# A factorization-machine tower with attention on one core: odd sets take four of six chunks in three fp32r passes, even sets three

### What does this kernel compute?

```python
e = jnp.stack([tbl_0[ids[:, 0]], ..., tbl_32[ids[:, 32]]], axis=1)      # 1024 x 33 x 128, fp32
row, col = np.triu_indices(33, k=1)
inner = e[:, row] * e[:, col]                                           # 1024 x 528 x 128
fm = relu(einsum('bpd,ad->bpa', inner, attn_W) + attn_b)
scores = einsum('ba,bpa->bp', gnn_feature, fm)
attn = softmax(scores, axis=1)
attn_output = einsum('bp,bpd->bd', attn, inner) * 100.0
h = concatenate([gnn_feature, attn_output, gnn_feature], axis=1)
h = maximum(h @ W_top1 + b_top1, 0.0)
h = maximum(h @ W_top2 + b_top2, 0.0)
y = h @ W_top3
```

### What does the change do?

In sets with an odd number, the third chunk too goes through three fp32r passes: `plain(s)` is 2 there and 3 in even sets. `high` and `low` of an odd set then hold four chunks instead of three, and main_a of an odd set does two plain chunks, waits for `low`, and does the third chunk in three passes. `high` and `low` grow for this, the `emb` ring goes from 14 buffers to 13, and `result` becomes a view of `fm`.

```diff
@@ -36,8 +36,10 @@
     KEPT = FIELDS - 1
     HALF = 2 * PAIRS
     CHUNK = HALF // 3
+    CHUNKS = 6
+    MOST_SPLIT = 4 * CHUNK
     X_RING, SPLIT_RING, FM_RING = 3, 3, 3
-    FIELD_RING, EMB_RING, EMB_SEMS = 12, 14, 4
+    FIELD_RING, EMB_RING, EMB_SEMS = 12, 13, 4
     GATHER_AHEAD = 3
     FINAL_LAG = 10
     SIDE_COPIES = 3
@@ -58,8 +60,8 @@
         last_t = sb("last_t", [P, 2, P])
         fields = sb("fields", [P, FIELD_RING, BROWS, WRAPPED])
         x = sb("x", [P, X_RING, 2 * HALF])
-        high = sb("high", [P, SPLIT_RING, HALF], fp32r)
-        low = sb("low", [P, SPLIT_RING, HALF], fp32r)
+        high = sb("high", [P, SPLIT_RING, MOST_SPLIT], fp32r)
+        low = sb("low", [P, SPLIT_RING, MOST_SPLIT], fp32r)
         fm = sb("fm", [P, FM_RING, 2 * HALF])
         gnn = sb("gnn", [P, BATCH])
         gnn_col = sb("gnn_col", [P, 2, BSETS, GROUPS, TSETS])
@@ -81,10 +83,10 @@
         b2 = sb("b2", [P, HIDDEN2 // P])
         neg_max = sb("neg_max", [P, 2])
         total = sb("total", [P, 3])
-        result = sb("result", [1, BATCH])
 
         x_flat = x[:, :, :].rearrange("p s n -> p (s n)")
         h1 = x_flat[:, 0:4 * BATCH].rearrange("p (m b) -> p m b", m=4)
+        result = fm[0:1, 0, 0:BATCH]
         h2 = x_flat[:, 4 * BATCH:6 * BATCH].rearrange("p (m b) -> p m b", m=2)
 
         main_psum = ctx.enter_context(nc.psum_tensor("main_psum", [P, 6, 512], fp32))
@@ -181,6 +183,16 @@
         def final_banks(n):
 
             return scores_psum[:, :, :] if n % 2 else main_psum[:, 4:6, :]
+
+        def plain(s):
+
+            return 2 if s % 2 else 3
+
+        def split_columns(s):
+            return slice(CHUNK * plain(s), CHUNK * CHUNKS)
+
+        def split_width(s):
+            return CHUNK * (CHUNKS - plain(s))
 
         def wait(eng, semaphore, value):
             if value > 0:
@@ -206,7 +218,7 @@
             sp.dma_start(b1[:, :], b_top1).then_inc(tower_loaded, 16)
             sp.dma_start(b2[:, :], b_top2).then_inc(tower_loaded, 16)
             sp.wait_ge(layer_copied, len(TOWER_JOBS))
-            sp.dma_start(out.rearrange("b o -> o b"), result[:, :]).then_inc(stored, 16)
+            sp.dma_start(out.rearrange("b o -> o b"), result).then_inc(stored, 16)
             sp.wait_ge(stored, 16)
 
         @block.gpsimd
@@ -327,8 +339,10 @@
                 dve.wait_ge(high_made, s + 1)
                 if s >= SPLIT_RING:
                     dve.wait_ge(main_done, 2 * (s - SPLIT_RING) + 2)
-                nc.vector.tensor_tensor(low[:, s % SPLIT_RING, :], x[:, s % X_RING, HALF:2 * HALF],
-                                        high[:, s % SPLIT_RING, :].bitcast(fp32), ALU.subtract).then_inc(low_made, 1)
+                width = split_width(s)
+                nc.vector.tensor_tensor(low[:, s % SPLIT_RING, 0:width], x[:, s % X_RING, split_columns(s)],
+                                        high[:, s % SPLIT_RING, 0:width].bitcast(fp32), ALU.subtract).then_inc(
+                                            low_made, 1)
 
             def final(n, banks):
                 dve.wait_ge(final_filled, n + 1)
@@ -450,8 +464,8 @@
                 act.wait_ge(product_ready, s + 1)
                 if s >= SPLIT_RING:
                     act.wait_ge(main_done, 2 * (s - SPLIT_RING) + 2)
-                nc.scalar.activation(high[:, s % SPLIT_RING, :], x[:, s % X_RING, HALF:2 * HALF], ACT.Copy).then_inc(
-                    high_made, 1)
+                nc.scalar.activation(high[:, s % SPLIT_RING, 0:split_width(s)], x[:, s % X_RING, split_columns(s)],
+                                     ACT.Copy).then_inc(high_made, 1)
 
             def copy_side(m):
                 n, at = side_block(m), slot("S", m)
@@ -488,7 +502,7 @@
                 width = cols.stop - cols.start
                 act.wait_ge(layer_filled, job + 1)
                 if layer == 2:
-                    nc.scalar.activation(result[0:1, cols], main_psum[0:1, job % TOWER_BANKS, 0:width],
+                    nc.scalar.activation(result[:, cols], main_psum[0:1, job % TOWER_BANKS, 0:width],
                                          ACT.Copy).then_inc(layer_copied, 1)
                 else:
                     to, bias = ((h1, b1), (h2, b2))[layer]
@@ -540,13 +554,24 @@
                 if side_final(i) is not None:
                     pe.wait_ge(final_multiplied, side_final(i) + 1)
 
+            def passes(s, c, to):
+                cols = slice(CHUNK * (c - plain(s)), CHUNK * (c - plain(s) + 1))
+                h, l = high[:, s % SPLIT_RING, cols], low[:, s % SPLIT_RING, cols]
+                nc.tensor.matmul(to, attn_w_high[:, :], h, start=True, stop=False)
+                nc.tensor.matmul(to, attn_w_low[:, :], h, start=False, stop=False)
+                return nc.tensor.matmul(to, attn_w_high[:, :], l, start=False, stop=True)
+
             def main_a(s):
                 free_slot(turn_of["A", s])
                 pe.wait_ge(product_ready, s + 1)
                 at = slot("A", s)
-                for c in range(3):
+                for c in range(plain(s)):
                     last = nc.tensor.matmul(main_psum[:, at + c, 0:CHUNK], attn_w[:, :],
                                             x[:, s % X_RING, CHUNK * c:CHUNK * (c + 1)], start=True, stop=True)
+                if plain(s) < 3:
+                    pe.wait_ge(low_made, s + 1)
+                for c in range(plain(s), 3):
+                    last = passes(s, c, main_psum[:, at + c, 0:CHUNK])
                 last.then_inc(main_done, 1)
 
             def main_b(s):
@@ -558,12 +583,7 @@
                 pe.wait_ge(low_made, s + 1)
                 at = slot("B", s)
                 for c in range(3):
-                    cols = slice(CHUNK * c, CHUNK * (c + 1))
-                    h, l = high[:, s % SPLIT_RING, cols], low[:, s % SPLIT_RING, cols]
-                    to = main_psum[:, at + c, 0:CHUNK]
-                    nc.tensor.matmul(to, attn_w_high[:, :], h, start=True, stop=False)
-                    nc.tensor.matmul(to, attn_w_low[:, :], h, start=False, stop=False)
-                    last = nc.tensor.matmul(to, attn_w_high[:, :], l, start=False, stop=True)
+                    last = passes(s, 3 + c, main_psum[:, at + c, 0:CHUNK])
                 last.then_inc(main_done, 1)
 
             def score(s):
```

### Where does the old version spend its time?

One profiled execution on the slowest core, in us unless ns is written; L12 is line 12 of the kernel. 1 busy time (PEld: TensorE's weight loads), 2 busy tenths in 40 slices (PEclk: granted clock), 3 DMA queues, 4 the chain that ended last, 5 costly groups with the idle time before them and its releaser, 6 DMA issues.

```text
span 1293.1 us, 21899 instructions
## 1 busy us (share of the span) xinstructions
PE 1246.0 (96%) x8820; PEld 878.7 (68%) x8820; DVE 1061.4 (82%) x725; ACT 904.2 (70%) x1007; POOL 655.6 (51%) x432
## 2 busy tenths in 40 slices
PE   4999999999999999999999999999999999999998
PEld 2666666777667776777667677677766777677765
DVE  5877788888988889888898889988898888988843
ACT  4777776777777777777767777677777777777752
POOL 7845448345475446744475533944546544651010
PEclk9999999999999999999999999999999999999999
DMA  3100000000000000000000000000000000000000
GB/s 92 28 18 15 15 13 18 13 15 17 9 20 18 14 13 11 22 13 17 17 11 18 15 13 15 15 15 15 17 10 17 17 13 13 10 21 6 1 1 1
DMA packets 10628, 20.76 MB, mean 16 GB/s; under 512 B 5025, under 2 KB 5793, under 8 KB 10530
## 3 DMA queue, kind: packets, MB, share of 16 engines
q0 software_dynamic: 8448, 17.32, 5.2%
q1 hardware_dynamic: 2082, 2.05, 0.5%
HBM read 19.34 MB, written 0.00 MB: 15 GB/s over the span
## 4 chain that ended last, share of the span: by engine, by line
PE 83%; DVE 7%; issue 5%; ACT 3%; DMA 1%; POOL 1%; POOLq 0%; DVEq 0%; SPq 0%; ACTq 0%
PE main_psum L548 32%; PE scores_psum L579 16%; PE main_psum L564 10%; PE main_psum L566 9%; PE main_psum L565 9%; PE main_psum L591 4%; DVE x L323 4%; DVE low L330 3%; PE main_psum L605 2%; ACT fm L445 2%; PE main_psum L650 2%; ACT weights L482 1%; POOL diag L261 0%; DMA emb<-table,index 0%; DVE neg_max L355 0%
## 5 line engine op out<-in xcount | busy, mean ns | idle before, releaser
L445 ACT ACTIVATE fm<-main_psum,attn_bias 128x1056 f32<-128x1056 f32 x512 | 582.7, 1141 | 313.4 <-PE main_psum L566 209.7
L323 DVE TENSOR_TENSOR x<-fields 128x2112 f32<-128x2112 f32 x256 | 616.5, 2413 | 158.4 <-PE main_psum L548 152.9
L216 POOL DMA_INDIRECT emb<-table,index x256 | 488.8, 1909 | 69.5 <-issue 61.1
L548 PE MATMUL main_psum<-x,attn_w 128*128 128x352 f32 x1536 | 508.6, 467 | 10.4 <-ACT fm L445 7.6
L548 PEld LDWEIGHTS main_psum<-x,attn_w 128*128 128x128 f32 x1536 | 279.2, 190 | 130.4 <-ACT fm L445 10.6
L330 DVE TENSOR_TENSOR low<-x,high 128x1056 fp32r<-128x1056 f32 x256 | 336.3, 1353 | 4.2 <-ACT high L453 4.2
L564 PE MATMUL main_psum<-high,attn_w_high 128*128 128x352 f32 x768 | 292.2, 381 | 21.5 <-DVE low L330 19.6
L453 ACT ACTIVATE high<-x 128x1056 fp32r<-128x1056 f32 x256 | 275.7, 1077 | 22.9 <-DVE x L323 22.9
L579 PE MATMUL scores_psum<-fm,gnn_col 128*32 128x264 f32 x4096 | 254.4, 389 | 0.0
L566 PE MATMUL main_psum<-low,attn_w_high 128*128 128x352 f32 x768 | 250.2, 326 | 0.0
L565 PE MATMUL main_psum<-high,attn_w_low 128*128 128x352 f32 x768 | 249.6, 325 | 0.0
(11 more groups left out here) (52 smaller groups left out, 303.5 us busy)
## 6 DMA issues: line engine op xcount, KB each, us to landing
emb<-table,index POOLq DMA_INDIRECT x256, 3.6
w<-w_top SPq DMA_DIRECT2D x1, 768.0 KB
gnn<-gnn_t SPq DMA_DIRECT2D x1, 512.0 KB, 3.7
w<-w_top SPq DMA_DIRECT2D x1, 512.0 KB
ids_raw<-ids_cols SPq DMA_DIRECT2D x1, 132.0 KB, 2.1
last_emb<-table,index POOLq DMA_INDIRECT x8, 4.5
attn_w<-attn_w_t SPq DMA_DIRECT2D x1, 64.0 KB, 2.0
base<-table_base SPq DMA_DIRECT2D x1, 1.0 KB, 1.9
```

Of the source, the lines that this page charges most:

```text
L216: nc.gpsimd.indirect_dma_start(out=emb[:, n % EMB_RING, v, :], out_offset=None, in_=table, in_offset=bass.IndirectOffsetOnAxis(ap=index[:, ...
L323: nc.vector.tensor_tensor(x[:, s % X_RING, :].rearrange("p (g k i) -> p g k i", g=GROUPS, k=SHIFTS), left, right, ALU.mult).then_inc(produ ...
L445: nc.scalar.activation(fm[:, s % FM_RING, HALF * part:HALF * (part + 1)].rearrange("p (c n) -> p c n", c=3), main_psum[:, at:at + 3, 0:CHU ...
L548: last = nc.tensor.matmul(main_psum[:, at + c, 0:CHUNK], attn_w[:, :], x[:, s % X_RING, CHUNK * c:CHUNK * (c + 1)], start=True, stop=True)
```

### What were the times without the change?

| what | value |
|---|---|
| time, median of 3 runs (lowest, highest) | 1294.67 us (1294.04, 1294.91) |
| the profiled execution: its time, its span | 1294.92 us, 1293.1 us |
| granted TensorE clock, mean | 0.997 of full speed |
| TensorE matmul busy | 1246.0 us, 96% |
| VectorE busy | 1061.4 us, 82% |
| ScalarE busy | 904.2 us, 70% |
| GpSimd busy | 655.6 us, 51% |
| main_b's matmuls (line 564) waiting for `low` | 19.6 us in 16 waits, the longest 2.8 us |
| one gather: GpSimd's instruction, issue to landing | 1909 ns mean, 3.6 us median |

### What did the forecast say?

TensorE, busy 96% of the span, was taken to bound the kernel. 13 us saved in odd sets, less about 8 given back behind the softmaxes, gave 1290 us, range 1281 to 1302.

### Faster or slower?

The kernel needs nearly the same time, 0.46% more.

The changed kernel takes 1300.05 us (median; 1296.25 to 1303.55) against 1294.52 before: a ratio of 1.0046, 95% interval 1.0029 to 1.0062, so it is about 0.5% slower: little, but the interval is clear of 1. The profiled execution spans 1301.8 us, 8.7 more than the one of before. It took 1303.55 us, the longest of the seven runs of the changed kernel and 3.5 us above their median, so what is read from it is somewhat too large.

What follows compares the result with a forecast made beforehand.

Steps and rivals of the forecast that it cites:

- The saving: TensorE, main_a and main_b of odd sets: about 0.10 us saved per set, 13 us for all 128.
- The slack for `low`: Ordinary pairs: `low` is wanted one chunk earlier, slack shrinks from 1.5 to 0.5 us, TensorE does not wait.
- What is given back behind the softmaxes: Behind seven softmaxes: 1 to 2 us lost per tile, 9 in sum, about 8 after overlap with existing waits.
- both mechanisms: Behind softmaxes: longer, earlier-wanted remainders make waits for `low` grow; fewer `emb` buffers put the `diag` fill 9 to 11 us later.
- The way to the other side: Late `low` and late `diag` each cost 2 to 3 us behind every softmax, 25 against 13: 1305 us; slower 0.28.
- The split's part of it: VectorE: a third more `high` and `low` in odd sets, 0.4 us per pair; waits for `low` behind softmaxes should grow.
- The ring's part: GpSimd: fill waits for fourth-block gathers to land, 9 to 11 us later, ending about when its first reader is due.

Runs made afterwards that it cites:

- The split alone: The changed kernel with the `emb` ring back at 14 buffers, the third block of `w1` loaded into a free part of `fm`: 1296.86 us against 1294.08.

### Why was the prediction wrong?

- **The main cause.** The saving in ordinary pairs is real, 11.5 us in the profiled execution, but the seven stretches behind the softmaxes, four pairs of sets each, grew from 287.4 to 304.5 us in sum, and the start by 3.2 us. That execution is the longest of seven, 3.5 us above the median. In these stretches TensorE does not set the pace: it waits for VectorE's `low` (the remainder that an fp32r pass needs) and, after the change, for GpSimd's `diag` (the softmax weights, filled in behind each softmax). Two parts of the change each lengthen them, and each was run by itself. The smaller `emb` ring alone, 14 buffers to 13, made the kernel before slower by 18 us (1312.13 against 1294.08). The split alone, with the ring at 14, took 1296.86 against 1294.08: its whole saving was used up.

- **The saving.** The prediction read 0.10 us per odd set, 13 us for all 128, from the start-to-start times of the passes. It measured about 0.12 us per pair in the 98 ordinary ones (919.0 to 907.4 us). The size was right; that all of it lies on TensorE's path was not, for the 28 pairs in the stretches, where TensorE waits, gave nothing that can be seen. The slack for `low` was right too: no ordinary pair shows a new wait of TensorE.

- **What is given back behind the softmaxes: the step that failed.** It was put at 1 to 2 us per tile, 9 us in sum, with some 8 left after overlap with the waits that were there. It measured 2.4 us per stretch, 17.0 us. The prediction saw both mechanisms there, and put too small a price on each: the split alone lengthened the stretches by 11.2 us (287.4 to 298.6) and the ring alone by 16.5 (to 303.9), each more than the 9 for both. Nor did the waits that were there take anything up: in the stretches TensorE waited for `low` about 16 us before and after, and 10 us for `diag` came on top. The clock and the start, which lost 3.2 us, stood in the sum at nothing. That the time lies within the forecast range all the same is due to the range's width: some 5 us of gain were forecast and 5.5 us were lost. The way to the other side that the prediction named, late `low` and late `diag`, is the one that the kernel took.

- **The split's part of it.** A longer odd remainder was priced as 0.4 us of VectorE per pair. With only the longer `high` and `low` put into the kernel before, and TensorE working as before, the time rose from 1294.44 to 1310.16 us, and a softmax stretch with a full clock from 40.6 to 42.05 us. From the end of one softmax to the end of the fill VectorE has hardly any idle time (0.25 us of 15.7 before), so the additions of four pairs pile up: two longer remainders ahead, a product and a pair of remainders that lose 0.3 us each beside the fill, and one more longer remainder, 1.5 us in sum. That TensorE wants `low` one chunk earlier comes on top: a stretch took 42.4 to 42.5 us with the whole split, 0.4 more than with the longer work alone, although its four pairs could have saved 0.5. Even with the fill cut, the second of the four pairs took 10.25 us with the split and 10.07 without; with the longer work alone, under the whole fill, it took 10.06. What VectorE's and ScalarE's longer work each cost was not run apart; the 1.5 us are read from VectorE's instructions.

- **The fill is what makes VectorE late.** With GpSimd's fill cut to one column of 32 from the second tile on, the split was 9.5 us faster than the kernel before with the same cut (1265.52 against 1275.01), and a stretch took about 37.8 us with it and 37.9 without. With the fill, a remainder of 1.25 us takes 3.1 to 3.2, about one remainder and one of GpSimd's copies, which take 2.0 us when VectorE is idle at the end of the program and 3.1 in the stretch. The Trainium skill ("SBUF — State Buffer", section "Who interferes with whom") says that a VectorE instruction with two SBUF inputs contends with a GpSimd instruction that reads SBUF, one holding off the other; both remainder and copy here are such instructions, and the trace agrees.

- **The ring's part.** The prediction had the chain right: the gathers of a tile's block 4 (counted from 0) now wait for the side step that also releases the fill, and the fill, behind their landing, came 9 us later (about 655.2 to 664.5 us), as forecast. It had the fill end "about when" its first reader is due; TensorE in fact waited 1.0 to 2.3 us for it in six of seven stretches, 10 us in sum. With the changed kernel's fill put ahead of those gathers, at 13 buffers, these waits were gone and the time was 1297.12 us, level with the 1296.86 of 14 buffers: in the changed kernel the ring costs through the late fill alone, some 3 us of the median.

- **The clock, a term left out.** In the stretch behind the fourth softmax TensorE waited 1.95 us for `low` and 2.28 for `diag` within 7 us, and then ran 5 us at a granted clock of 0.66 on average, with its six plain records taking 3.36 us instead of 2.04. By the mean granted clock the span lost 3.4 us of clock before and 13.7 after. A fall cost time where it lay behind the last wait of its stretch: of the six stretches with a wait for `diag`, the four of that kind took 44.0 to 44.3 us, the two where it lay ahead of that wait 42.5 and 43.0. With the fill on time and a full clock a stretch took 42.5 too, so the late fill costs the changed kernel mostly through the fall behind it. Its timed runs fit that: 1296.25 us at a mean clock of 0.995, 1300.05 at 0.991, 1303.55 at 0.990. Where a wait followed, the fall was made up: with the split alone 13.7 us of clock were lost, and with the change and its fill put first 1.7, at spans of 1294.9 and 1295.0 us, since in the former the wait for `low` behind the fall was 0.6 us and in the latter, without a fall, 2.25.

- **The parts don't add.** Split alone costs 2.8 us and ring alone 18, both together 5.5. With the ring at 13 the split brings the time from 1312.1 to 1300.05 us, about all that it saves in ordinary pairs; with the ring at 14 nothing. That fits a stretch whose length is set by the later of two engines, GpSimd's fill or VectorE's remainders: where no fall of the clock cost time, a stretch took 42.1 us with the ring alone, 42.4 with the split alone and 42.5 with both. No run varied this by itself.

- **What stays open.** Among the kernels with the longer remainder the start took 43.1 to 44.5 us, against 41.2 to 42.5 without it. Part is a fall of the clock behind an early wait, which the profiled execution of the kernel before happens to lack and five of the other seven show; part is a second wait for `low`, 1.5 us where it was 0.4. It was not taken apart further. Nor was it found why the ring alone waited 6.8 us for `diag` in one stretch, where issuing the four gathers took 10 us and not 7.

### What carries over to other kernels?

An engine that is busy 96% of the span can still be second in the stretches where it matters: count the extra work of a helper engine in the stretch where that engine has no idle time, over all instructions until it has caught up, and not by its average. A buffer given up from one ring to pay for another is a change of its own; follow what waits for the freed slot, and what waits behind that in the same queue. Where two late engines meet at one consumer, price each alone; here the later of the two, and not the sum, came nearest, and a fall of TensorE's clock behind the last wait came on top.

### What did the hardware show that was not expected?

Beside GpSimd's copies VectorE's instructions took nearly the same time whatever their size: two remainders of 1,056 columns 6.20 us, one of 1,408 and one of 1,056 columns 6.50, two products of 2,112 columns 6.51, where alone they take 2.42, 2.79 and 4.62 us. And a kernel with 12 us more of lost TensorE clock in its profile (the split with 14 buffers) ended at the same time as one without (the change with the fill put first), as a later wait made up for it.
